# Dividing a dense head's values on ScalarE, by sums that lie by tokens

### What does this kernel compute?

```python
q = (x @ Wq).reshape(b, n, HEADS, DIM) * DIM ** (-0.5)
kv_scores, indices = _pk(x, Wq_pk, pk_keys)   # softmax over the 16 best of 4096 entries
ind = indices + offsets[None, None, :, None]
k = jnp.einsum('bnhk,bnhkd->bnhd', kv_scores, keys_table[ind])
v = jnp.einsum('bnhk,bnhkd->bnhd', kv_scores, values_table[ind])
sim = jnp.where(causal, jnp.einsum('bihd,bjhd->bhij', q, k), neg)
attn = jax.nn.softmax(sim, axis=-1)
out = jnp.einsum('bhij,bjhd->bhid', attn, v)
return out.transpose(0, 2, 1, 3).reshape(b, n, HEADS * DIM) @ Wo
```

### What was edited?

VectorE's `finish_dense` now divides only the keys. A new `take_values` on ScalarE copies the undivided values from PSUM to `v_dense`; after TensorE's transpose, ScalarE's `transpose_values` makes four scaled copies, one for each block of 128 tokens, with the reciprocal sum of each token as the scale. These sums lie by tokens in the new tile `rsum_tok`, which VectorE's `settle` fills. A new semaphore `c_vals` tells TensorE that the values are in `v_dense` and that their half of the bank is free.

```diff
             def mix_dense(k, c, first):
                 if c % CH == 0 and (hd >= 2 or not first):
                     pe.wait_ge(c_dense, k.count(D, hd - 1))
                     pe.nop(nofuse=True)
+                    pe.wait_ge(c_vals, k.count(D, hd - 1))
+                    pe.nop(nofuse=True)
...
             def transpose_values(k, hd):
-                pe.wait_ge(c_dense, k.count(D, hd + 1))
+                pe.wait_ge(c_vals, k.count(D, hd + 1))
...
             def transpose_values(k, hd):
                 act.wait_ge(c_vt_ps, k.count(D, hd + 1))
-                nc.scalar.copy(vv[:, k.odd, :, hd, :], ps[:, MISC, 0:256].rearrange("x (b d) -> x b d", b=NB)
-                               ).then_inc(c_vt_sb, 1)
+                for b in range(NB):
+                    last = nc.scalar.mul(vv[:, k.odd, b, hd, :], ps[:, MISC, b * E:(b + 1) * E],
+                                         rsum_tok[:, k.odd, b, hd:hd + 1])
+                last.then_inc(c_vt_sb, 1)
+
+            def take_values(k, hd, first):
+
+                vals = slice(E, P) if hd % 2 == 0 else slice(0, E)
+                act.wait_ge(c_mm, k.count(STEPS, 2 * PIECE + CH * (hd + 1)))
+                if hd > 0 or not first:
+                    act.wait_ge(c_vt_ps, k.count(D, hd))
+                nc.scalar.copy(v_dense[vals, :], ps[vals, ACC + (k.odd + hd) % 2, :]).then_inc(c_vals, 1)
...
             def beside(k, c, first, more):
+                    if c == CH * (hd + 1) + LAG + 1:
+                        take_values(k, hd, first)
                     if c == VALUES[hd] + 1:
                         transpose_values(k, hd)
...
             def settle(k, b):
                 nc.vector.tensor_copy(turn_in[:, b, E + D:E + AUG], weight_sum[:, 0:D])
+                nc.vector.tensor_copy(rsum_tok[:, k.odd, b], weight_sum[:, 0:D])
...
             def finish_dense(k, hd, first):
-                keys, vals = (slice(0, E), slice(E, P)) if hd % 2 == 0 else (slice(E, P), slice(0, E))
+                keys = slice(0, E) if hd % 2 == 0 else slice(E, P)
                 bank = ACC + (k.odd + hd) % 2
                 dve.wait_ge(c_mm, k.count(STEPS, 2 * PIECE + CH * (hd + 1)))
                 dve.wait_ge(c_rsum_in, k.count(D * 16, 16 * (hd + 1)))
-                tt(kt[keys, k.odd, hd // 2, :], ps[keys, bank, :], rsum_wide[keys, :], ALU.mult)
-                if hd > 0 or not first:
-                    dve.wait_ge(c_vt_ps, k.count(D, hd))
-                tt(v_dense[vals, :], ps[vals, bank, :], rsum_wide[vals, :], ALU.mult).then_inc(c_dense, 1)
+                tt(kt[keys, k.odd, hd // 2, :], ps[keys, bank, :], rsum_wide[keys, :], ALU.mult).then_inc(c_dense, 1)
```

More of the change, by code:

```diff
@@ L210, in build @@
         v_dense = sb("v_dense", [P, N])
+        rsum_tok = sb("rsum_tok", [P, 2, NB, D])
         table = sb("table", [P, 2, PIECE, KV])
@@ L312, in build @@
         c_dense = sem("c_dense")
+        c_vals = sem("c_vals")
         c_vt_ps = sem("c_vt_ps")
```

### What did one profiled run look like?

The page is one execution under the profiler, slowest core; times in us unless marked ns, Lnnn a source line. Parts: engine busy times, 40 slices in busy tenths (PEclk is TensorE's granted clock), DMA queues, the critical chain, the costliest instruction groups (busy, mean ns, idle before and its releaser), DMA issues.

```text
span 10991.8 us, 172201 instructions
## 1 busy us (share of the span) xinstructions
PE 9212.6 (84%) x31892; PEld 4619.1 (42%) x31892; DVE 8746.1 (80%) x31482; ACT 6892.6 (63%) x16396; POOL 7092.6 (65%) x6264
## 2 busy tenths in 40 slices
PE   3564798888888898888889888988988888998499
PEld 3452344444444444444444444444444444444145
DVE  6535888888888888888888888888888888888573
ACT  1112666666667676666767677766767676776374
POOL 2002777777767676776777676777777676766573
PEclk6555999999999999999999999999999999999797
DMA  1002555555555554555555555555555555555352
GB/s 45 19 0 52 132 122 120 120 123 123 122 123 121 121 127 115 123 121 122 123 122 125 121 124 122 124 121 117 123 120 127 121 124 120 122 120 120 73 130 60
DMA packets 755324, 1210.91 MB, mean 110 GB/s; under 512 B 154544, under 2 KB 552048, under 8 KB 754000
## 3 DMA queue, kind: packets, MB, share of 16 engines
q1 hardware_dynamic: 527696, 777.11, 30.0%
q0 software_dynamic: 198656, 407.24, 16.5%
q10 hardware_dynamic: 27648, 12.60, 0.5%
HBM read 1124.78 MB, written 71.63 MB: 109 GB/s over the span
## 4 chain that ended last, share of the span: by engine, by line
DVE 44%; PE 29%; DVEq 12%; issue 9%; ACT 3%; POOL 1%; DMA 1%; ACTq 0%; SPq 0%; POOLq 0%
PE ps L768 12%; DVE arena L1526 10%; PE ps L752 4%; DVE arena L1367 4%; DVE arena L1509 3%; DVEq L1477 3%; DVE neg_max L1612 2%; DVE top L1399 2%; DVE arena L1507 2%; PE ps L812 2%; DVEq L1461 2%; PE ps L706 2%; DVE cand_rest L1367 2%; DVE onehot L1468 2%; DVEq L1466 2%
## 5 line engine op out<-in xcount | busy, mean ns | idle before, releaser
L549 POOL DMA_INDIRECT arena<-keysvals,rows x6144 | 6949.9, 1131 | 3346.7 <-issue 2299.9
L768 PE MATMUL ps<-arena,table 128*128 128x512 f32 x10240 | 5491.3, 618 | 24.9 <-issue 11.6
L1058 ACT ACTIVATE arena<-ps 128x512 f32<-128x512 f32 x5120 | 3066.6, 600 | 2043.2 <-PE ps L752 2017.0
L1526 DVE SCALAR_TENSOR_TENSOR arena<-arena 128x1024 f32<-128x1024 f32 x2560 | 3106.0, 1219 | 641.1 <-ACT arena L1058 496.0
L1069 ACT ACTIVATE arena<-arena,weight 128x128 f32<-128x128 f32 x6144 | 2702.1, 503 | 161.3 <-DVE arena L1509 106.7
L768 PEld LDWEIGHTS ps<-arena,table 128*128 128x128 f32 x10240 | 2026.8, 200 | 1015.9 <-issue 826.1
L752 PE MATMUL ps<-cells,pick 120*128 120x512 bf16 x5120 | 2030.9, 397 | 229.1 <-ACT arena L1058 162.6
L812 PE MATMUL ps<-arena 64*128 64x128 f32 (+3 forms) x2048 | 864.0, 504 | 476.9 <-ACT arena L1093 465.8
L752 PEld LDWEIGHTS ps<-cells,pick 120*128 120x128 bf16 x5120 | 562.0, 110 | 1358.9 <-issue 1344.3
L837 PEld LDWEIGHTS ps<-arena 128*128 128x128 f32 x5120 | 778.7, 202 | 533.5 <-issue 533.5
L1093 ACT ACTIVATE arena<-ps,neg_max 128x128 f32<-128x128 f32 (+3 forms) x1024 | 529.1, 517 | 515.2 <-DVE neg_max L1612 465.0
(11 more groups left out here) (202 smaller groups left out, 8524.5 us busy)
## 6 DMA issues: line engine op xcount, KB each, us to landing
table<-tables SPq DMA_DIRECT2D x640, 512.0 KB
cells<-split_i SPq DMA_DIRECT2D x320, 768.0 KB
arena<-keysvals,rows POOLq DMA_INDIRECT x6144
cells<-split_j SPq DMA_DIRECT2D x960, 64.0 KB
rsum_wide<-rsums SPq DMA_DIRECT2D x160, 256.0 KB
split_i<-parts SPq DMA_DIRECT2D x320, 96.0 KB
split_j<-parts SPq DMA_DIRECT2D x160, 192.0 KB
arena<-x SPq DMA_DIRECT2D x32, 512.0 KB, 3.8
```

The lines of the kernel that those rows point to most:

```text
L549: pool.indirect_dma_start(gathered[:, n % SLOTS, s, :], None, keysvals[:, :], bass.IndirectOffsetOnAxis(ap=rows[:, k.odd, b, at:at + 1], a ...
L768: nc.tensor.matmul(ps[:, bank, :], table[:, n % 2, c % PIECE, :], ring[:, c // SEL % RING, c % SEL, :], start=(c % CH == 0), stop=(c % CH ...
L1058: nc.scalar.activation(ring[:, c // SEL % RING, c % SEL, :], ps[:, U + c % 2, :], ACT.Exp).then_inc(c_expo, 1)
L1526: nc.vector.scalar_tensor_tensor(out=e, in0=e, scalar=1.0, in1=e, op0=ALU.is_ge, op1=ALU.mult, accum_out=dense_sum[:, m:m + 1]).then_inc(c ...
```

### What were the times without the change?

| what | value |
|---|---|
| median of 3 runs | 10987.08 us (10979.34 to 10991.93) |
| profiled execution, time / span | 10993.62 us / 10991.8 us |
| TensorE (PE) busy | 9212.6 us, 84% |
| VectorE (DVE) busy | 8746.1 us, 80% |
| ScalarE (ACT) busy | 6892.6 us, 63% |
| GpSimd (POOL) busy | 7092.6 us, 65% |
| chain that ended last, by engine | DVE 44%, PE 29%, DVEq 12%, issue 9%, ACT 3% |
| granted TensorE clock, mean | 0.903 |

### What happened to the run time?

Run time went down by 1.5%.

| | before | after |
|---|---|---|
| median of 4 runs | 10988.76 us | 10823.23 us |
| ratio | | 0.9851, 95% interval 0.9834 to 0.9868 |
| span of the profiled execution | 10991.8 us | 10816.6 us |
| VectorE busy | 8746.1 us | 8633.1 us |
| ScalarE busy | 6892.6 us | 7049.7 us |

Most telling are the last two rows of the table. TensorE has the same 31892 matmul records and is busy 131 us less, and its clock is granted higher.

What follows compares the result with a forecast made beforehand. The prediction took TensorE (84% busy) and VectorE (80%) to share the bound, with the chain mostly on VectorE. It summed 90 + 30 - 35 = 85 us of gain, so 10902 us, between 10835 and 10975.

Steps and rivals of the forecast that it cites:

- TensorE's wait for the divided values: At head 0's end TensorE stands 4.80 us until VectorE divides the values; about once a row, roughly 150 us over 32 rows.
- The 90 us of work that VectorE loses: On VectorE, 160 divisions of 64x512 go, 110 us, and 128 small copies come, 19 us; net gain 90 us.
- Only 30 us of the wait are won: At TensorE's transpose, 30 us of the 150 us wait count as gain, since TensorE meets late VectorE again in attention steps.
- ScalarE's extra 190 us cost 35 us: ScalarE's added copies, 1.2 us a head, 190 us in all, mostly fit its idle time; 35 us charged as loss.
- The way to slower: ScalarE's 190 us land between exponentials TensorE needs and are paid in full, VectorE's 90 won: 11087 us; slower had 0.10.

### Why was the prediction wrong?

The main cause of the gain is TensorE's clock. Before the change TensorE idled nearly 5 us at the first dense head of each row, waiting for VectorE to divide the values; its granted clock fell from 1.00 to 0.50 in that wait and stayed there for about 13.6 us in the row that was read closely, so that matmul pairs of 1.02 us took 1.91. Stretches of 10 to 17 us at half clock came 32 times, about once a row. With the change two of them are left; in a row read closely TensorE waits 1.64 us, and the half clock lasts about 3.4 us. Two runs show that this is the cause. With the wait put back into the changed kernel it took 10966 us, not 10823. With the same wait, but filled with matmuls of constants, it took 10821 us, at a mean clock of 0.923 in place of 0.909. So the clock is worth 144 us by these two times, or 129 us when each is set against the kernel before as measured beside it (25 and 154 us below it): 4.0 to 4.5 us a row, against 165 us in all. And in the kernel before, with no work moved, filling that wait alone brought 138.5 us.

The Trainium skill, on the page "TensorE: Matmul & The Clock Gate", section "HAM oscillation — how this bites in real kernels", tells of waits in a loop that put the clock down in every iteration, and prices them at the throttled time times (1 − 1.2/2.4). The trace agrees with the mechanism: stretches of 10 to 17 us at a granted clock of 0.50 came about once a row before the change. As an estimate by that formula, the 11.6 us that TensorE worked at half clock in that one row before the change give 5.8 us a row; 4.0 to 4.5 us are measured.

Point by point:

- *TensorE's wait for the divided values comes about once a row, 150 us in all.* Right: it was 150.7 us in 34 times.
- *The 90 us of work that VectorE loses are the real gain.* This step failed. VectorE's busy time did fall, by 113 us, but when a multiplication of the same length was put back on VectorE, the changed kernel took 10808 us, no longer than 10823. VectorE had 44% of the chain of waits before and has 44% now; here a large share of the chain did not make its work worth its length.
- *Only 30 us of the wait are won, since TensorE meets a late VectorE again.* This step failed too: the term was mis-sized, since it priced the wait as a delay only. With the wait filled, the transpose came 2.35 us later in the one row compared than in the changed kernel, and the time was the same, though less half clock may hide some 39 us of such a delay, by an estimate from the time at half clock. What was left out is what idling does to the matmuls behind it: 129 to 144 us where the sum had 30. The trace of the kernel before held it, in the stretch of 5049 to 5059 us that was read for the prediction: a pair at 1.10 us ahead of the wait and one at 1.91 us behind.
- *ScalarE's extra 190 us cost 35 us.* ScalarE's busy time rose by 157 us, and no loss was seen: with the wait filled in the kernel before, and nothing moved to ScalarE, the time was 10846 us, above the changed kernel's 10823 rather than below it. That kernel also keeps VectorE's division, and no run takes ScalarE's work away alone, so that it costs nothing is argued and not shown.
- *The way to slower: ScalarE's 190 us are paid in full.* It did not happen: the kernel became faster, and ScalarE still waits 230.7 us of 1304 for TensorE, against 273.5 before.

So 90 us that are not there, about 100 to 114 us too few for the wait, and a charge of 35 us that was not seen gave 85 us where 165 were measured. That the direction was right is luck in part: the gain that was forecast was VectorE's work, and the gain that came was the clock. The clock's 129 to 144 us leave some 20 to 36 us of the 165, and no run says what brings them; with the wait put back into the changed kernel, 25 us of gain are left.

What else stays open: why the half clock lasted 13.6 us behind one wait and 3.4 us behind another is not shown. The clock alone does not price every kernel. With VectorE's work put back the mean was 0.914, below the 0.920 of the changed kernel, TensorE was busy 663 us at half clock and not 537, and the time was no longer.

### What carries over to other kernels?

Where TensorE waits, look behind the wait: compare the length of the same matmul on both sides and read the granted clock in narrow windows. If it is at half, price the slow stretch as well as the wait, and see whether other engines hide the delay itself. Before moving work between engines to shorten such a wait, try the cheap test of filling it with matmuls that nobody reads: here that alone brought 138.5 us, where the whole change brought 165.

### What did the runs show of the hardware?

That TensorE is busy without a gap does not bring the clock back at once: in the kernel before it worked from 5055.75 to 5067.3 us at the level of 1.2 GHz before 2.4 GHz was granted again, and in the changed kernel from about 5277.9 to 5281.3. The clock can also fall when the wait is already over: in the changed kernel TensorE was at work again from 5277.16 us, and the fall came at about 5277.9. Matmuls whose product is thrown away hold the clock up: with 3.18 us of them in the wait it stayed at 1.00 from 5276 to 5290 us.
